# Banded attention in quarters of the TensorE array, three share transposes for two heads, and the second block's weights loaded early

## The chip, the cores and the metric

One core of a Trainium2 chip. The metric is device microseconds for one launch of the whole program, the median of several runs. Lower is better.

## The reference

Two blocks run one after the other on x of shape (2, 2048, 256), all in f32. The first is a gated delta rule with an average beside it; the change touches only its queues, its memory and its end. Its normed output, x_norm, goes in as x to the second:

```python
# two layers, each:
h = shift_token(x)                       # right half of the features moved one token on
q, k, v = split(h @ wqkv, 3)             # 8 heads of 64
q = l2norm(q) * qs; k = l2norm(k) * ksc; q, k = rotary_xpos(q, k)
# local attention: windows of 128 queries, each sees its own window and the one before (256 keys)
mask = (i < j) | (i > j + WINDOW) | (j == -1)      # WINDOW = 128
attn = softmax(where(mask, -big, 8 * q @ k.T))
x = x + (attn @ v) @ wo
h = shift_token(x)
h = (h - mean(h)) / sqrt(var(h) + 1e-5) * lg + lb
a, g = split(h @ w1 + b1, 2)             # 682 hidden
x = x + (a * gelu(g)) @ w2 + b2
```

Then out = layernorm(x_norm + x). A query sees at most 129 keys, those from 128 tokens back up to itself. A block of 64 queries therefore reaches over 192 keys; the kernel before computes all 256 of the two windows for all 128 queries and masks.

## The kernel before

**Delta block.** `delta_layer` runs 16 windows of 128 tokens for both batches. Each engine has its own queue of pieces: projections (P), front (F), doublings (D) and end (E), for different windows in one step. The order of the pieces within a step is a string of letters for each engine (`ORDER_PE`, `ORDER_DVE`, `ORDER_ACT`, `ORDER_POOL`). SyncE stores each normed window to memory (`store`). At its end SyncE waits for all stores, the block of code closes, and another small block lets GpSimd clear every semaphore that the delta block held.

**Setup.** `setup` is a block of code of its own, between the two. SyncE loads wqkv, wo, w1, w2 and the rotary table for both layers, ScalarE's queue loads the rotary scales, GpSimd builds the mask. TensorE multiplies w1 by the layernorm's offset lb, in matmuls with one moving column, for a bias; VectorE and GpSimd fold the layernorm's gain lg into w1 and pack the last 42 hidden columns into `w1tail`.

**Attention and MLP block.** `ffn_layers` has 64 units: 2 layers x 16 windows x 2 batches. A step of every engine's queue takes three units at once: `mlp` for unit n, `att` for n+1, `frt` (front: projection, norm, rotation, transposes) for n+2. The order of the pieces in a step is written out by hand for each engine (`step`), and waits are on semaphores (`Signal`), one count for each use. For a unit the pieces are:

- front: `rows_in` (GpSimd copies x to `xw`), `xT_turn`, `xT_out`, `project` 0 to 2 (q, k, v), `squares`, `norm_sum`, `by_cos`, `by_sin`, `roots`, `rot_sum`, `scaled`, `qk_turn` 0 and 1, `qT_out`, `kT_out`, `v_out`. `tables_in` makes the unit's rotary table. `kT` and `V` hold two windows; `carry_k` and `carry_v` copy the new one to the old one's place.
- attention, by groups g of two heads: `scores` part 0 and 1 (TensorE, four heads each, even heads on rows 0 to 63 into bank S[0], odd heads on rows 64 to 127 into S[1]), `row_max` g (mask and maximum), `exponents` g, `shares` g, `probs_turn` g (transposes the shares into bank T), `probs_out` g (copies T to `ET[g]`), `attend` 0 and 1 (into bank O), `oT_out`.
- MLP: `out_project`, `residual`, `shift_down`, `yT_out`, `shift_back`, `stats`, `stats_shifted`, `rstd_of`, `normed`, `z_turn`, `zT_out`, `hidden`, `gelu` 0 and 1, `gated` 0 and 1, `down` 0 and 1, `finish`. In layer 1 `finish` also adds x_norm and takes statistics, and GpSimd's `last_norm` makes the output.

TensorE's queue of a step before the change:

```python
do(att, scores, 0); do(mlp, out_project); do(frt, xT_turn); do(mlp, shift_down); do(att, scores, 1)
do(mlp, shift_back); do(frt, project, 0); do(att, probs_turn, 0); do(frt, project, 1); do(mlp, z_turn)
do(att, probs_turn, 1); do(mlp, hidden, 0, 1); do(mlp, hidden, 0, 0); do(att, probs_turn, 2)
do(frt, project, 2); do(att, attend, 0); do(mlp, hidden, 1, 0); do(mlp, hidden, 1, 1)
do(att, probs_turn, 3); do(frt, qk_turn, 0); do(mlp, down, 0); do(mlp, down, 1); do(frt, qk_turn, 1)
do(att, attend, 1)
```

In the trace one f32 matmul of the kernel stands as two passes (two weight loads and two MATMUL rows) and one transpose as one pass: `scores` part 0, four matmuls, is x8.

## Time and profile before

| | us |
|---|---|
| median of 3 runs | 2426.29 |
| lowest, highest | 2419.15, 2427.78 |
| the profiled execution, its own time | 2424.13 |
| its span, first to last instruction | 2422.3 |
| mean granted TensorE clock | 0.961 of full |

The profiled execution's time is 1.8 us more than its span and 2.2 us under the median. Busy shares of the span: TensorE 91%, its weight loads 73%, VectorE 70%, ScalarE and GpSimd 50% each. The span has three stretches: the delta block up to 793 us, the setup up to 853 us, and the attention and MLP block for the rest. A busy share says how full an engine is in a stretch; what a change is worth is read from the order of time in one step.

### The profile page before, as it was taken

What the parts mean: (1) busy time and instruction counts of PE and PEld (TensorE: products, weight loads), DVE (VectorE), ACT (ScalarE), POOL (GpSimd) and SP (SyncE); (2) the same over time, 40 slices, a digit from 0 to 9 for tenths busy, and PEclk for the clock granted to TensorE, in tenths of its full rate; (3) what the DMA queues carried; (4) which work ended last, traced back from release to release, by engine and by line L of the source; (5) the groups of instructions that cost most, each with busy time, mean ns of one, the idle gap of its engine ahead of it and who ended that gap; (6) DMA issues with size and microseconds to landing.
All of it is one profiled execution on the core that took longest, in us unless ns stands there. A gap on an engine that the chain in (4) does not pass through costs nothing.

```text
span 2422.3 us, 51811 instructions
## 1 busy us (share of the span) xinstructions
PE 2201.4 (91%) x15089; PEld 1757.9 (73%) x15089; DVE 1700.8 (70%) x5026; ACT 1219.0 (50%) x3278; POOL 1215.9 (50%) x1802
## 2 busy tenths in 40 slices
PE   4799999999988569999999999999999999999997
PEld 4688888888877537777777777777777777676765
DVE  3588888888985046767676766667676767777774
ACT  3455555565542025555555555555555555555553
POOL 0545645645544145454454545455555656565653
PEclk9799999999999579999999999999999999999999
DMA  3000000000000500000000000000000000000000
GB/s 96 1 6 6 10 5 5 10 5 5 10 6 10 182 5 1 0 0 0 0 0 0 0 0 0 0 1 6 13 10 13 9 13 9 13 9 13 9 13 9
DMA packets 28454, 30.40 MB, mean 13 GB/s; under 512 B 5353, under 2 KB 27207, under 8 KB 28359
## 3 DMA queue, kind: packets, MB, share of 16 engines
q1 hardware_dynamic: 26632, 28.88, 3.6%
q8 instruction: 59, 0.97, 0.2%
q10 hardware_dynamic: 1728, 0.26, 0.1%
q14 instruction: 35, 0.29, 0.0%
HBM read 20.75 MB, written 8.39 MB: 12 GB/s over the span
## 4 chain that ended last, share of the span: by engine, by line
PE 57%; issue 3%; POOL 2%; DVE 1%; POOLq 0%; DVEq 0%; ACT 0%
PE f_H L1322 13%; PE f_H L1334 7%; PE f_F L1228 7%; PE f_F L1229 7%; PE f_O L1280 5%; PE f_T L1264 5%; PE f_S L1253 4%; PE f_H L1289 3%; PE f_F L1238 2%; PE f_H L1325 1%; POOL f_rstd L1727 1%; PE f_H L1302 1%; DVE f_x L1439 1%; PE f_H L1296 1%; PE f_H L1309 1%
## 5 line engine op out<-in xcount | busy, mean ns | idle before, releaser
L1322 PE MATMUL f_H<-f_zT,r_w 128*128 128x128 f32 x2560 | 331.6, 283 | 2.4 <-ACT f_gel L1607 1.2
L1322 PEld LDWEIGHTS f_H<-f_zT,r_w 128*128 128x128 f32 x2560 | 302.2, 193 | 24.9 <-issue 10.6
L1412 DVE CUSTOM_DVE_ANT_0 f_masked<-r_mask,f_S 128x256 f32<-128x256 f32 x512 | 189.1, 415 | 125.2 <-PE f_S L1253 122.4
L1667 POOL TENSOR_TENSOR f_rot<-f_rc,f_rs 128x512 f32<-128x512 f32 x128 | 162.9, 1273 | 224.7 <-DVE f_rs L1399 221.5
L1579 ACT ACTIVATE f_E<-f_masked,f_nmax 128x256 f32<-128x256 f32 x512 | 255.1, 502 | 40.8 <-DVE f_nmax L1412 39.4
L1432 DVE COPY f_ET<-f_T 128x512 f32<-128x512 f32 x256 | 174.5, 682 | 74.8 <-PE f_T L1264 74.6
L1661 POOL TENSOR_TENSOR f_rn<-f_rf,r_nhalf 128x8 f32<-128x8 f32 x128 | 213.7, 1670 | 10.7
L1228 PE MATMUL f_F<-r_wqkv,f_xT 128*128 128x512 f32 x384 | 199.9, 603 | 1.3 <-DVE f_rs L1399 0.8
L1229 PE MATMUL f_F<-r_wqkv,f_xT 128*128 128x512 f32 x384 | 197.9, 597 | 0.0
L1425 DVE TENSOR_SCALAR f_E<-f_E,f_rsum 128x256 f32<-128x256 f32 x512 | 189.8, 412 | 9.1
L1334 PE MATMUL f_H<-r_w,r_uT 128*128 128x256 f32 x768 | 176.5, 380 | 0.7 <-ACT f_gel L1611 0.5
L648 DVE SCALAR_TENSOR_TENSOR a_conv<-a_pre,a_cw,a_conv 128x256 f32<-128x256 f32 x288 | 148.7, 570 | 18.6 <-ACT a_prem L794 18.6
L1264 PE MATMUL f_T<-r_ident,f_E 128*128 128x128 f32 x1024 | 155.6, 275 | 5.2 <-DVE f_E L1425 2.5
L1264 PEld LDWEIGHTS f_T<-r_ident,f_E 128*128 128x128 f32 x1024 | 119.2, 141 | 51.4 <-issue 48.2
L1334 PEld LDWEIGHTS f_H<-r_w,r_uT 128*128 128x128 f32 x768 | 141.1, 190 | 17.3 <-issue 1.0
L1280 PEld LDWEIGHTS f_O<-f_ET,f_V 128*64 128x64 f32 x2048 | 109.2, 137 | 59.5 <-issue 59.5
L1253 PE MATMUL f_S<-f_kT,f_qT 64*128 64x256 f32 x1024 | 147.1, 406 | 2.0 <-DVE f_nmax L1412 1.2
L1706 POOL TENSOR_SCALAR f_ve<-f_mv 128x1 f32<-128x1 f32 x64 | 14.9, 233 | 258.5 <-DVE f_mv L1456 258.5
L1674 POOL TENSOR_TENSOR f_qk<-f_rot,f_rn 128x512 f32<-128x512 f32 x128 | 133.4, 1042 | 19.4 <-POOL f_rn L1661 13.3
L1229 PEld LDWEIGHTS f_F<-r_wqkv,f_xT 128*128 128x128 f32 x384 | 73.8, 192 | 93.3 <-issue 93.3
L1280 PE MATMUL f_O<-f_ET,f_V 128*64 128x128 f32 x2048 | 140.1, 279 | 0.0
L554 PE MATMUL a_Q<-a_G,a_T 128*128 128x128 f32 x768 | 122.1, 289 | 19.2 <-DVE a_G L722 18.0
(231 smaller groups left out, 5297.9 us busy)
## 6 DMA issues: line engine op xcount, KB each, us to landing
x_norm<-r_X SPq DMA_DIRECT2D x32, 128.0 KB, 1.7
f_xn<-x_norm SPq DMA_DIRECT2D x32, 128.0 KB, 2.1
out_dram<-f_y SPq DMA_DIRECT2D x32, 128.0 KB, 1.7
r_X<-in_x_dram SPq DMA_DIRECT2D x2, 1792.0 KB, 11.1
r_wqkv<-in_wqkv_dram SPq DMA_DIRECT2D x1, 3072.0 KB
r_w<-in_w_dram SPq DMA_DIRECT2D x2, 1364.0 KB, 11.9
r_rope<-in_rope_dram SPq DMA_DIRECT2D x1, 2048.0 KB
r_w<-in_w_dram SPq DMA_DIRECT2D x2, 640.0 KB
```

Source lines behind the costliest of these rows:

```text
L1228: pe.matmul(bank[:], xT[b][:, 0, 1:W + 1], wqkv[:, l, 0, part * INNER:(part + 1) * INNER], start=True, stop=False)
L1229: pe.matmul(bank[:], xT[b][:, 1, 0:W], wqkv[:, l, 1, part * INNER:(part + 1) * INNER], start=False, stop=True)\
L1253: mm = pe.matmul(S[e][:, j * 256:(j + 1) * 256], qT[rows, c, :], kT[b][rows, c, :, :].rearrange("p a k -> p (a k)"), start=True, stop=True)
L1264: mm = pe.transpose(T[:, (2 * j + a) * W:(2 * j + a + 1) * W], E[g % 2][:, j, a * W:(a + 1) * W], ident[:])
L1280: mm = pe.matmul(O[64 * e:64 * e + 64, c * W:(c + 1) * W], V[b][:, a, h * DH:(h + 1) * DH], ET[2 * part + e][:, j, a, :], start=(a == 0), ...
L1322: mm = pe.matmul(bank[:, i * W:(i + 1) * W], w1[:, l, k, cols], zT[:, k, :], start=(k == 0), stop=(k == 1))
L1334: mm = pe.matmul(H0[:, 0:D], uT[:, c, :], w2[:, l, c, :], start=(c == 0), stop=(c == NU - 1))
L1412: low = dve.tensor_tensor_reduce(masked[g % 2][:, j, :], mask[:, window, :], S[g % 2][:, j * 256:(j + 1) * 256], 1.0, 3e38, ALU.add, ALU.m ...
L1425: share = dve.tensor_scalar(E[g % 2][:, j, :], E[g % 2][:, j, :], rsum[:, h:h + 1], None, ALU.mult)
L1432: dve.tensor_copy(ET[g][:].rearrange("p j a k -> p (j a k)"), T[:]).then_inc(eT_ready.sem, 1)
L1579: e = act.activation(E[g % 2][:, j, :], masked[g % 2][:, j, :], ACT.Exp, scale=-1.0, bias=nmax[:, h:h + 1], accum_out=psum_e[:, h:h + 1])
L1661: pool.tensor_tensor(rn[:, part, :], rf[:, part, :], nhalf[:, 0:FH], ALU.pow).then_inc(rn_ready.sem, 1)
```

## The change

1. **Scores in quarters.** Queries 0 to 63 and 64 to 127 of a window become separate matmuls against 192 keys (`BAND`). Each uses 64 rows and 64 columns of the array. For one pair of heads: two matmuls of 192 columns, two of 128 and two of 64, where there were two of 256. Where the 192 keys would wrap, the band is kept in an order that puts the 128 keys that both kinds of half share into a full 128 columns.
2. **Three transposes.** Two heads' shares, 2 x 192 columns, are transposed as three blocks of 128 where there were four. Mask, `masked`, `E`, `ET` shrink from 256 to 192 columns a head.
3. **Attend in two kinds.** `attend_wide` meets the 128 shared keys (64 moving columns for each half of the queries, all rows), `attend_narrow` the other 64 keys (64 rows, 64 columns of the array). A copy `Vs` of v, by ScalarE (`v_ahead`, `v_shift`), brings these keys to the right rows.
4. **Layernorm's gain and offset** are applied in `zT_out`, which moves from ScalarE (one copy) to VectorE (two instructions from the bank), so the fold of w1 and the matmuls for the bias go, and with them `setup`.
5. **Weights early.** The delta block's front tiles are freed before the program of the block is written, and layer 0's weights lie in their place. SyncE loads them (`load_front`) and GpSimd fills the masks (`fill`) and clears the spent semaphores when the last window's front is over. Layer 1's weights are loaded at the start of the second block. All stores are waited for by VectorE in the second block. The block that cleared all semaphores goes.
6. **Orders.** All four `ORDER_` strings of the delta block, and the hand-written orders of the second. Two waits on `C_ready(w - 1, b, NLEV - 1)` are added in the doublings.

```diff
-        ORDER_PE = "EDDEEDEEPDDPDPEDPPDPDDDDPDDFEDDEDFDDEDEDFDDFDFDFD"
-        ORDER_POOL = "DPDDDEDFDDDFDPDEDDFFF"
+        ORDER_PE = "DEDEEDDDPPDPDEPPDDEPDDEPDDFDDEDDFDEEDDEDFDDFDFDDF"
+        ORDER_POOL = "PPDDDFDDDEDDFDDFDEFFD"
...
+                if w == NW - 1 and fill:
+                    fill()
                 step(w, w % 2)
...
+            def fill():
+                front_over(pool)
+                pool.memset(t["mask"][:], 0.0).then_inc(filled, 1)
...
+                for old in old_signals:
+                    pool.sem_clear(old)
...
-            with sp.Fori(0, NW) as w:
+            load_small(sp, a, t)
+            with sp.Fori(0, NW - 2) as w:
                 for b in range(B):
                     store(w, b)
-            sp.wait_ge(stored, 16 * UNITS)
+            front_over(sp)
+            load_front(sp, a, t)
+            for w in (NW - 2, NW - 1):
+                for b in range(B):
+                    store(w, b)
...
             for j in range(2):
                 c = 2 * part + j
-                for e in range(2):
-                    rows = slice(64 * e, 64 * e + 64)
-                    mm = pe.matmul(S[e][:, j * 256:(j + 1) * 256], qT[rows, c, :],
-                                   kT[b][rows, c, :, :].rearrange("p a k -> p (a k)"), start=True, stop=True)
+                for k in range(2):
+                    for half in range(2):
+                        for e in range(2):
+                            wide, narrow = (0, W) if e == 0 else (HW, 0)
+                            if half == e:
+                                if k == 1:
+                                    continue
+                                at, key, size = 0, half * HW, BAND
+                            else:
+                                at, key, size = ((wide, half * W, W), (narrow, HW + (1 - half) * HW, HW))[k]
+                            rows = slice(64 * e, 64 * e + 64)
+                            mm = pe.matmul(S[e][half * HW:(half + 1) * HW, j * BAND + at:j * BAND + at + size],
+                                           qT[rows, c, half * HW:(half + 1) * HW],
+                                           kT[b][rows, c, :, :].rearrange("p a k -> p (a k)")[:, key:key + size],
+                                           start=True, stop=True)
...
+            shares = E[g % 2][:].rearrange("p j k -> p (j k)")
+            for i in range(3):
+                mm = pe.transpose(T[:, i * W:(i + 1) * W], shares[:, i * W:(i + 1) * W], ident[:])
...
+        def attend_wide(l, w, b, part):
+            for c in (2 * part, 2 * part + 1):
+                for half in range(2):
+                    for e in range(2):
+                        h = 2 * c + e
+                        pe.matmul(O[64 * e:64 * e + 64, c * W + half * HW:c * W + (half + 1) * HW],
+                                  V[b][:, half, h * DH:(h + 1) * DH], ET[c][:, 2 * e, half * HW:(half + 1) * HW],
+                                  start=(c == 0 and half == 0), stop=False, skip_group_check=True)
+        def attend_narrow(l, w, b, part):
+                        rows = slice(HW * e, HW * (e + 1))
+                        values = Vs[b][rows] if half != e else V[b][rows, 1 - e]
+                        mm = pe.matmul(O[64 * e:64 * e + 64, c * W + half * HW:c * W + (half + 1) * HW],
+                                       values[:, h * DH:(h + 1) * DH], ET[c][rows, 1, half * HW:(half + 1) * HW],
+                                       start=False, stop=True, skip_group_check=True)
...
+        def zT_out(l, w, b):
+            dve.wait_ge(*h1_full(n, 1))
+            for k in range(2):
+                out = dve.tensor_scalar(zT[:, k, :], H1[:, k * W:(k + 1) * W], ln[:, 0, l, k:k + 1], ln[:, 1, l, k:k + 1],
+                                        ALU.mult, ALU.add)
```

The queues of a step after the change, as written (VectorE's `row_max` g now waits for both banks of scores):

```text
TensorE: att scores 0, mlp out_project, att scores 1, mlp shift_down, frt xT_turn, mlp shift_back, att probs_turn 0,
  frt project 0, att probs_turn 1, mlp z_turn, frt project 1, mlp hidden (0,0), (0,1), frt project 2, mlp hidden (1,0), (1,1),
  att probs_turn 2, frt qk_turn 0, mlp down 0, att probs_turn 3, frt qk_turn 1, mlp down 1, att attend_wide 0, 1, attend_narrow 0, 1
VectorE: row_max 0, 1, residual, stats, shares 0, stats_shifted, probs_out 0, shares 1, normed, row_max 2, norm_sum 0, zT_out,
  row_max 3, by_cos 0, by_sin 0, norm_sum 1, by_cos 1, probs_out 1, shares 2, gated 0, by_sin 1, shares 3, probs_out 2, gated 1,
  probs_out 3, finish
ScalarE: exponents 0, yT_out, xT_out, exponents 1, squares 0, v_ahead, exponents 2, squares 1, exponents 3, gelu 0, gelu 1,
  qT_out, v_out, kT_out, v_shift, oT_out
GpSimd: tables_in, rows_in, carry_x, rstd_of, roots 0, rot_sum 0, roots 1, scaled 0, rot_sum 1, scaled 1, carry_y, carry_v,
  carry_k, last_norm (layer 1)
```

## Rows read from the trace of the kernel before

**Rows 1.** The page, the chain that ended last, by engine.

```profile
PE 57%; issue 3%; POOL 2%; DVE 1%; POOLq 0%; DVEq 0%; ACT 0%
```

**Rows 2.** Busy time of each engine by stretch (delta block, setup, second block).

```profile
60.00:800.00 740.00, 651.11 (x4922) 596.60 (x4922) 603.46 (x1481) 383.82 (x1110) 374.49 (x649) 0.94 0.02 7
800.00:840.00 40.00, 25.30 (x116) 24.67 (x116) 1.11 (x2) 0.00 (x0) 7.06 (x9) 0.50 0.77 268
...
1000.00:2380.00 1380.00, 1335.80 (x8923) 994.15 (x8922) 975.01 (x3158) 739.96 (x1912) 747.87 (x1015) 1.00 0.02 6
```

**Rows 3.** Timeline from the delta block's end to the second block's start.

```profile
792.46 0.41 DVE L773 TENSOR_SCALAR r_X<-a_xs,a_mv,a_rstd 128x256 f32<-128x256 f32 x1 [0.81 <-POOL a_rstd L1006]
...
804.53 0.09 POOL L153 MEMSET s_one<- 1x1 f32 x1 [12.11 <-POOLq L1852]
...
853.56 0.10 POOL L1734 MEMSET f_yT<- 128x1 f32 x1 [2.44 <-issue]
...
855.72 0.40 POOL L1645 COPY f_xw<-r_X 128x256 f32<-128x256 f32 x1
...
856.22 0.66 PE L1218 MATMUL f_F<-r_ident,f_xw 128*128 128x128 f32 x2 [9.73 <-POOL f_xw L1645]
```

**Rows 4.** Timeline of TensorE over one step of layer 0 (start, busy, group).

```profile
1500.01 0.38 PE L1309 MATMUL f_H<-r_ident,f_z 128*128 128x128 f32 x2
...
1500.87 3.84 PE L1322 MATMUL f_H<-f_zT,r_w 128*128 128x128 f32 x32
1504.54 0.60 PE L1264 MATMUL f_T<-r_ident,f_E 128*128 128x128 f32 x4
...
1512.92 0.60 PE L1238 MATMUL f_F<-r_ident,f_qk 128*128 128x128 f32 x4
1513.45 1.09 PE L1280 MATMUL f_O<-f_ET,f_V 128*64 128x128 f32 x16
1514.50 1.14 PE L1253 MATMUL f_S<-f_kT,f_qT 64*128 64x256 f32 x8
1515.57 2.00 PE L1289 MATMUL f_H<-r_wo,f_oT 128*128 128x256 f32 x8
...
1518.47 0.33 PE L1296 MATMUL f_H<-r_ident,f_x 128*128 128x128 f32 x1 [0.69 <-DVE f_x L1439]
...
1523.83 0.38 PE L1309 MATMUL f_H<-r_ident,f_z 128*128 128x128 f32 x2
```

**Rows 5.** Groups by line and shape, 1000 to 2350 us (count | busy, mean ns | idle).

```profile
L1412 DVE CUSTOM_DVE_ANT_0 f_masked<-r_mask,f_S 128x256 f32<-128x256 f32 x450 | 166.2, 415 | 97.8 <-PE f_S L1253 95.2
L1432 DVE COPY f_ET<-f_T 128x512 f32<-128x512 f32 x228 | 155.4, 682 | 60.9 <-PE f_T L1264 60.9
...
L1554 ACT ACTIVATE f_V<-f_F 128x512 f32<-128x512 f32 x57 | 34.9, 612 | 2.4 <-PE f_F L1229 2.4
...
L1464 DVE TENSOR_SCALAR f_z<-f_H,f_mv,f_rstd 128x128 f32<-128x128 f32 x56 | 22.3, 399 | 0.0
```

**Rows 6.** Timeline of GpSimd in a step of layer 1.

```profile
2014.53 0.61 POOL L1700 COPY f_V<-f_V 128x512 f32<-128x512 f32 x1 [2.62 <-PE f_O L1280]
...
2016.41 1.24 POOL L1731 TENSOR_SCALAR f_y<-f_ysum,f_mv,f_rstd 128x256 f32<-128x256 f32 x1 [0.30 <-POOL f_rstd L1727]
...
2017.71 0.40 POOL L1645 COPY f_xw<-r_X 128x256 f32 x1
```

**Rows 7.** Timeline of TensorE in the same step of layer 1.

```profile
1999.81 0.38 PE L1309 MATMUL f_H<-r_ident,f_z 128*128 128x128 f32 x2
...
2018.17 0.44 PE L1218 MATMUL f_F<-r_ident,f_xw 128*128 128x128 f32 x2 [0.80 <-POOL f_xw L1645]
...
2023.75 0.38 PE L1309 MATMUL f_H<-r_ident,f_z 128*128 128x128 f32 x2
```

**Rows 8.** Timeline of GpSimd as the last window's doublings begin.

```profile
742.94 0.79 POOL L989 COPY a_Sx<-a_R 128x256 f32<-128x256 f32 x2
748.03 0.40 POOL L989 COPY a_R<-a_Sx 128x256 f32<-128x256 f32 x1 [4.29 <-DVE a_Sx L727]
```

More of the change, by code:

```diff
@@ L292, in delta_layer @@
[L292 removed]
+        emat = each("emat", [P, D], fb)
+        kb = each("kb", [P, D], fb)
         tT = by_pair("tT", [P, 2, 3, P])
@@ L407, in as_next, with front_over, pairs @@
             return run.rearrange("p (q t x) -> p t q x", t=t, x=s)
+        front.close()
+        ffn_weights(nc, outer, t)
+        loaded0, small_loaded, filled = t["loaded0"], t["small_loaded"], t["filled"]
+        t["stored"] = stored
+        def front_over(eng):
+            for b in range(B):
+                eng.wait_ge(*fam_full(NW - 1, 1 + b))
+                eng.wait_ge(*em_ready(NW - 1, b))
+            eng.wait_ge(*est_ready(NW - 1))
         block = ctx.enter_context(nc.Block())
-        def pairs(eng, projections, averages, products, doublings, end, order, looped=True):
+        def pairs(eng, projections, averages, products, doublings, end, order, looped=True, fill=None):
             def step(w, g):
@@ L1191, in do, with layers @@
             piece(*unit, *part)
-    def layers(eng, step):
+    def layers(eng, step, ready=None):
         step(None, None, (0, 0, 0))
@@ L1203, in layers @@
             more = l < DEPTH - 1
+            if more and ready:
+                ready()
             step((l, NW - 1, 0), (l, NW - 1, 1), (l + 1, 0, 0) if more else None)
```

498 lines of the change are left out of this document (241 added, 257 removed).

## The prediction

> **What bounds the kernel now.** I first read the page's chain of what ended last: 57% of the span is TensorE's own work and 3% time that nothing explains [rows 1]. The table by stretch then says where. In the second block TensorE is busy for 1335.8 of 1380 us, VectorE for 975, ScalarE 740, GpSimd 748; in the delta block TensorE 651 and VectorE 603 of 740; in the setup nothing is full, and the clock is granted at 0.50, its lower level of 1.2 GHz [rows 2]. The third view is the timeline between the blocks: the last write of the delta block ends at 792.87, the first matmul of the second starts at 856.22, 63.4 us later. 12.1 us of that is GpSimd's queue before the setup's first instruction (stores landing, two changes of block, the clearing of semaphores), 49 us the setup [rows 3].
>
> The fourth view is TensorE's timeline over one step: z_turn to z_turn takes 1523.83 - 1500.01 = 23.82 us in layer 0 [rows 4] and 23.94 in layer 1 [rows 7]. Prices from it [rows 4]: two transposes are busy 0.38, four 0.60, so one is 0.11 and the last has a tail of 0.27. Hidden: 32 passes from 1500.87 to 1504.54, 0.115 each, with 128 weight columns and 128 moving. Attend: (1.09 - 0.27) / 15 = 0.055 a pass, half of what 128 columns take, so the two column halves run at once. Scores: 8 passes of 256 columns in 1.07; one after the other they would take 8 x 0.215 = 1.72, in pairs 0.86, so the two row halves run at once too, and 0.21 is lost at the edge. The qk transposes before attend take 0.53 for 0.44 of work, attend 1.05 for 0.88, scores 1.07 for 0.86: each change between the whole array and a divided one costs about 0.2 (estimate from these three). There are 7 in a step.
>
> **The change, part by part, in a step of layer 0.**
> - Transposes of shares: 16 to 12, 4 x 0.11 = -0.44.
> - Scores: each part is two head pairs x two passes, and the longest quarter of the array streams 192 columns (0.161) in place of 256 (0.215): 4 x 0.054 x 2 parts = -0.43; the quarters that stream 128 and then 64 load once more, +0.03. Sum -0.40, if four quarters run at once. The trace has halves by rows and halves by columns at once, each alone, never four quarters. Bounds: 0.65 us a part (all at once) and 24 passes x 0.055 = 1.32 (no denser than the densest start of passes seen). I take the first: both kinds of half are in the rows.
> - Attend: 32 passes become 64, all with 64 weight columns and 64 moving columns. Moving 64 takes 0.054; loading 64 is half of hidden's 0.115, about 0.06. In pairs 32 x 0.06 = 1.92 to 1.98 against 32 x 0.055 = 1.75: +0.24. Bounds: +0 and, if no denser than 0.055, 64 x 0.055 - 1.75 = +1.77.
> - Changes of the array's division: into wide, wide to narrow, none to the next step's scores 0, out of it, into scores 1, out of it: 5 against 7, -0.40.
> - Waits: shift_down waits 0.69 for the residual [rows 4]. Scores 1 now stands between out_project and shift_down and covers that. In its place shift_back, with only xT_turn's 0.22 ahead of it, waits about 0.3 for ScalarE's yT, and out_project, behind shorter scores, about 0.1 for oT; the first probs_turn's new wait for shares replaces an old one at hidden, +0.1. Sum -0.15.
>
> Together -1.15 us, 32 steps: **-37 us**.
>
> VectorE gets shorter: eight row maxima of 256 columns (415 ns) lose 64 columns, four copies of 512 (682 ns) lose 128; the slope between 256 and 512 is 1 ns a column, so -0.5 and -0.5. zT_out adds two like L1464 (399 ns, 0.33 apart), +0.7 [rows 5]. ScalarE gains two copies (612 ns each) [rows 5] and loses about 0.5 in the exponents and the 0.38 of zT. Neither is full: TensorE hides them, and without that cover they would cost their own length, 0.7 us a step at most.
>
> **A step of layer 1.** Here it is GpSimd that is late. From the copy of V (2014.53) over last_norm's y (ends 2017.65) to xw (ends 2018.11), 3.6 us, and TensorE waits 0.80 for it [rows 6, 7]. After the change the same chain also holds carry_k (0.65, like carry_v's 0.61 and its gap) and tables_in (0.7): 0.65 + 0.70 - 0.12 (carry_x, now behind) longer, 4.9 us. It starts 0.35 after attend's end, so xw stands at 5.3 after the start of scores 0. TensorE's own way there: scores 0.76, wait 0.12, out_project 1.91, scores 0.85, shift_down 0.2: 3.84. So it waits 1.4, of which 0.35 stood as other waits in layer 0: 23.82 - 1.15 + 1.1 = 23.77 against 23.94, 30 steps: **-5 us**. Bounds: 22.7 (chain hidden) to 24.1.
>
> **Between the blocks.** The 63.4 us become one change of block (GpSimd's 2.4), 2.7 from there to the first matmul as now, and tables_in ahead of xw, 0.7: 5.8, a gain of 57.6. Layer 0's weights must be there: all of both layers moved in about 40 us at 0.77 of the DMA engines [rows 2]; half of it, some 20 us, is issued once the last window's front is over, near 745, and 48 us are left. It is hidden; without that cover 20. Layer 1's loads lie under 760 us of layer 0. The cost is `fill`: GpSimd's queue stops ahead of the last window's doublings. Estimate: 18 memsets, selects and copies of 0.1 to 0.8, about 7 us, and 46 clears; 124 clears took at most 12.1 less 5, so 0.055 each, 2.5. In the queue behind it is the first C copy (742.94), on which TensorE's next level waits; GpSimd's next call is at 748.03 [rows 8]. So 9.5 us against 4.3 of idle: +5, bounds 0 and 10. Net **-53 us**.
>
> **Delta block.** All four orders change. TensorE idles 89 of 740 us there [rows 2], which bounds a gain; a loss has no row. I take 0, and -12 to +12 as bounds (an eighth of the idle).
>
> Sum: -37 - 5 - 53 = -95 on the execution's own 2424.1 (span 2422.3), 2329; the median lies 2.2 above it: **2331 us**.
>
> A rule that speaks against this: the Trainium skill, "TensorEngine Tiling (Array Packing)", Restrictions and Gotchas, says different row tiles cannot access the same PSUM bank at once. No trace here has row halves in one bank: scores puts them in S[0] and S[1]. attend_narrow's row halves both write bank O, on different partitions. By that rule, read strictly, the third rival below holds.
>
> **Rivals.**
> 1. The array takes passes no faster than attend now, one per 0.055. Then scores are 2 x (1.32 - 0.86) = +0.92, attend +1.77, with -0.44 - 0.40 - 0.15: +1.7 a step, 62 steps +105, less 53: 2478, slower. For it: no row has passes denser. Against: they start in pairs already, so 0.055 is half a pass's own 0.11. It decides at (53 + 12) / 62 = +1.05 a step.
> 2. Only the 64-column passes of attend keep 0.055 each, scores run in quarters: -1.15 - 0.24 + 1.77 = +0.4 in layer 0 and, as attend's end starts GpSimd's chain, +1.3 in layer 1: -53 + 13 + 39, 2425, no change.
> 3. Only attend_narrow runs one pass after another: 32 x 0.055 against 0.98, +0.8 a step: 2381.
> 4. GpSimd's chain in layer 1 is hidden after all: another -0.95 x 30: 2303.
> 5. Weights late or an idle-bound tail: the gain between the blocks falls by 20: 2351.
>
> **How the numbers follow.** Chances: forecast (2315 to 2350) 0.55, rival 4 0.12, rival 5 or a worse delta order 0.10, rival 3 0.09, rival 2 0.06, rival 1 0.08. 2295 to 2385 holds 0.86 less what errors in the delta block push out. 0.5% is 12 us, about what a measurement of this kernel tells from no change. Faster: forecast and rivals 3, 4, 5, 0.86; same: rival 2, 0.06; slower: rival 1, 0.08.
>
> **What would show it.** Step length in layer 0 near 22.7 and in layer 1 near 23.8; scores x24 in about 0.65 plus the edge, attend in two groups x32 of about 1 us each; no 0.69 wait at shift_down; TensorE's wait for xw near 1.4 in layer 1; the first matmul of the second block about 6 us after the delta block's last write, itself near 798. Passes of 64 columns that start 0.055 apart one by one would make it wrong; so would a delta block that is longer by more than 12 us.

## The result and the profile after the change

The changed kernel takes **2319.16 us** (median of 4 runs, 2315.96 to 2321.43) against 2425.47 for the kernel before on the same chip (2419.15 to 2427.78): ratio **0.9565** [0.9543, 0.9586]. The forecast was 2331 in a range of 2295 to 2385. The sum of its parts was -95 us and the spans of the profiled executions show -105.6 (2422.3 to 2316.7); that the total is this near hides two misses of opposite sign. Where the time went, from the rows below:

| stretch | before | after | measured | forecast |
|---|---|---|---|---|
| delta block, to its last write | 792.87 | 768.82 | -24.1 | +5 |
| from there to the second block's first matmul | 63.35 | 5.46 | -57.9 | -57.6 |
| second block, to the end | 1566.1 | 1542.4 | -23.7 | -42 |

The page's chain of what ended last [rows 1]: less of it is TensorE's own work (57% to 49%), and more is GpSimd's (2% to 5%), ScalarE's and VectorE's. In this view "issue" is time in which an engine waited for nothing that the profile shows.

```profile
PE 49%; issue 5%; POOL 5%; ACT 3%; DVE 3%; POOLq 1%; DVEq 0%; ACTq 0%
```

The second block by windows [rows 2] (us, then busy time with instructions of PE, PEld, DVE, ACT, POOL; granted clock, DMA share, GB/s). In 1380 us TensorE is busy 20.7 us less than before, ScalarE 50 more.

```profile
900.00:2280.00 1380.00, 1315.06 (x12585) 998.97 (x12584) 984.58 (x3322) 789.63 (x1999) 756.12 (x1026) 1.00 0.02 6
```

Timeline between the blocks [rows 3]: the last write, one change of block (2.40 us), GpSimd's own start, xw, first matmul. Nothing in it waits for weights.

```profile
768.41 0.41 DVE L679 TENSOR_SCALAR r_X<-a_xs,a_mv,a_rstd 128x256 f32<-128x256 f32 x1 [0.81 <-POOL a_rstd L913]
...
770.78 0.10 POOL L1736 MEMSET f_yT<- 128x1 f32 x1 [2.40 <-issue]
...
773.62 0.40 POOL L1647 COPY f_xw<-r_X 128x256 f32<-128x256 f32 x1
...
774.28 0.66 PE L1171 MATMUL f_F<-r_ident,f_xw 128*128 128x128 f32 x2 [8.23 <-POOL f_xw L1647]
```

What that cost GpSimd's queue in the delta block [rows 8]: `fill` runs from 713.14, with 6.5 us of memsets and selects, then 3.55 us in which its queue clears semaphores, 10 us in all (forecast 9.5).

```profile
713.14 0.74 POOL L918 MEMSET r_mask<- 128x768 f32 x1
...
719.49 0.15 POOL L940 MEMSET r_mask<- 64x64 f32 x1
723.19 0.76 POOL L896 COPY a_Sx<-a_R 128x256 f32<-128x256 f32 x2 [3.55 <-issue]
```

TensorE over a step of layer 0 [rows 4]. Here and below a step is z_turn to z_turn. Steps alternate between 23.09 and 23.50 us, as the program's loop jumps back after every second one; in the kernel before they are 23.79 and 23.81.

```profile
1207.06 1.15 PE L1243 MATMUL f_O<-f_ET,f_V 128*64 128x64 f32 x32
1208.14 0.27 PE L1257 MATMUL f_O<-f_ET,f_V 64*64 64x64 f32 x1
1208.15 0.27 PE L1257 MATMUL f_O<-f_ET,f_Vs 64*64 64x64 f32 x1
1208.25 0.22 PE L1257 MATMUL f_O<-f_ET,f_V 64*64 64x64 f32 x1
1208.26 0.27 PE L1257 MATMUL f_O<-f_ET,f_Vs 64*64 64x64 f32 x2
...
1209.01 0.32 PE L1216 MATMUL f_S<-f_kT,f_qT 64*64 64x128 f32 x1
...
1211.99 0.89 PE L1216 MATMUL f_S<-f_kT,f_qT 64*64 64x192 f32 x24
1212.88 0.33 PE L1274 MATMUL f_H<-r_ident,f_x 128*128 128x128 f32 x1
...
1213.80 0.33 PE L1280 MATMUL f_H<-r_ident,f_yT 128*128 128x128 f32 x1 [0.33 <-ACT f_yT L1601]
1214.43 0.55 PE L1229 MATMUL f_T<-r_ident,f_E 128*128 128x128 f32 x3 [0.30 <-DVE f_E L1412]
...
1228.99 1.22 PE L1312 MATMUL f_H<-r_w,r_uT 128*128 128x256 f32 x4
1230.15 1.15 PE L1243 MATMUL f_O<-f_ET,f_V 128*64 128x64 f32 x32
1232.45 0.89 PE L1216 MATMUL f_S<-f_kT,f_qT 64*64 64x192 f32 x24
...
1240.51 0.44 PE L1287 MATMUL f_H<-r_ident,f_z 128*128 128x128 f32 x2 [0.25 <-DVE f_z L1451]
```

These rows show the following. Scores x24 last 0.89 from 1211.99 to the next group, so (0.89 - 0.22) / 23 = 0.029 us a pass, four quarters at once. Attend_wide takes 1.08 and attend_narrow 0.87, counted to the first pass of the next scores, beside which its last three passes start. Three transposes of shares take 0.33 to the next group where four took 0.44, the 0.11 each that was summed. Shift_down no longer waits 0.69. New are the waits of shift_back (0.33), the first probs_turn (0.30) and, every second step, z_turn (0.25). The last four passes of `down` take 1.16. Where the loop jumps back, attend_wide to scores 0 is 2.30 (1230.15 to 1232.45) where it was 1.95 (1207.06 to 1209.01).

A step of layer 1, GpSimd [rows 6] and then TensorE's wait for it [rows 7]. The chain from V to xw's end takes 4.80 us (forecast 4.9), TensorE waits 1.13 or 0.85 for it (1.4).

```profile
1911.52 0.61 POOL L1702 COPY f_V<-f_V 128x512 f32<-128x512 f32 x1 [4.50 <-PE f_O L1257]
1912.07 0.61 POOL L1696 COPY f_kT<-f_kT 128x512 f32<-128x512 f32 x1
...
1915.16 0.73 POOL L1654 TENSOR_TENSOR f_tab<-r_rope,r_scales 128x256 f32<-128x256 f32 x1
1915.84 0.48 POOL L1647 COPY f_xw<-r_X 128x256 f32 x1
```
```profile
1916.38 0.44 PE L1171 MATMUL f_F<-r_ident,f_xw 128*128 128x128 f32 x2 [1.13 <-POOL f_xw L1647]
```

The groups of [rows 5] after: a row maximum is 351 ns (415), a copy of ET 552 (682); both are shorter by what their columns gave.

```profile
L1398 DVE CUSTOM_DVE_ANT_0 f_masked<-r_mask,f_S 128x192 f32<-128x192 f32 x512 | 155.1, 351 | 155.9 <-PE f_S L1216 155.9
...
L1419 DVE COPY f_ET<-f_T 128x384 f32<-128x384 f32 x256 | 141.3, 552 | 55.8 <-PE f_T L1229 54.3
```

### The profile page after: what moved, and what is told of

Read it like the earlier page. It is cut to its first block, busy times and chain, and to the rows that moved or that the text cites. A ratio compares the mean times of both kernels' runs of the same rounds, so it can differ in the third digit from the quotient of the medians.

```text
span 2316.7 us, 59779 instructions
## 1 busy us (share of the span) xinstructions
PE 2098.8 (91%) x18784; PEld 1694.5 (73%) x18784; DVE 1690.1 (73%) x5146; ACT 1260.6 (54%) x3342; POOL 1220.0 (53%) x1810
## 4 chain that ended last, share of the span: by engine, by line
PE 49%; issue 5%; POOL 5%; ACT 3%; DVE 3%; POOLq 1%; DVEq 0%; ACTq 0%
PE f_H L1300 13%; PE f_H L1312 8%; PE f_F L1181 6%; PE f_F L1182 6%; PE f_O L1243 3%; PE f_O L1257 3%; PE f_T L1229 3%; PE f_F L1191 2%; PE f_S L1216 2%; ACT L1586 2%; PE f_H L1303 1%; PE f_H L1287 1%; POOL f_rstd L1711 1%; ACT f_E L1586 1%; POOL f_kT L1696 1%
## 5 line engine op out<-in xcount | busy, mean ns | idle before, releaser
L1398 DVE CUSTOM_DVE_ANT_0 f_masked<-r_mask,f_S 128x192 f32<-128x192 f32 x512 | 155.1, 351 | 155.9 <-PE f_S L1216 155.9
L1586 ACT ACTIVATE f_E<-f_masked,f_nmax 128x192 f32<-128x192 f32 x512 | 228.2, 448 | 8.3 <-DVE f_nmax L1398 5.9
L1412 DVE TENSOR_SCALAR f_E<-f_E,f_rsum 128x192 f32<-128x192 f32 x512 | 208.6, 449 | 9.1
L1300 PEld LDWEIGHTS f_H<-f_zT,f_w 128*128 128x128 f32 x1280 | 157.9, 196 | 34.1 <-DVE f_zT L1458 17.1
L1419 DVE COPY f_ET<-f_T 128x384 f32<-128x384 f32 x256 | 141.3, 552 | 55.8 <-PE f_T L1229 54.3
L1300 PEld LDWEIGHTS f_H<-f_zT,r_w 128*128 128x128 f32 x1280 | 154.9, 192 | 30.8 <-issue 15.3
L1300 PE MATMUL f_H<-f_zT,f_w 128*128 128x128 f32 x1280 | 160.0, 282 | 3.3 <-DVE r_uT L1468 1.7
L1300 PE MATMUL f_H<-f_zT,r_w 128*128 128x128 f32 x1280 | 155.4, 277 | 0.0
L458 PEld LDWEIGHTS a_Q<-a_G,a_T 128*128 128x128 f32 x768 | 101.5, 193 | 37.7 <-issue 34.5
L1216 PE MATMUL f_S<-f_kT,f_qT 64*64 64x192 f32 (+2 forms) x3072 | 116.7, 279 | 4.5 <-DVE f_nmax L1398 1.6
```

Source lines behind the costliest of these rows:

```text
L458: mm = pe.matmul(Q[b][:, f * P:(f + 1) * P], T[b][:, f, :], G[b][:, f, :], start=True, stop=True)
L1216: mm = pe.matmul(S[e][half * HW:(half + 1) * HW, j * BAND + at:j * BAND + at + size], qT[rows, c, half * HW:(half + 1) * HW], kT[b][rows, ...
L1300: mm = pe.matmul(bank[:, i * W:(i + 1) * W], w1[l][:, k, cols], zT[:, k, :], start=(k == 0), stop=(k == 1))
L1398: low = dve.tensor_tensor_reduce(masked[g % 2][:, j, :], mask[:, window, j, :], S[j][:, (g % 2) * BAND:(g % 2 + 1) * BAND], 1.0, 3e38, ALU ...
L1412: share = dve.tensor_scalar(E[g % 2][:, j, :], E[g % 2][:, j, :], rsum[:, h:h + 1], None, ALU.mult)
L1419: dve.tensor_copy(ET[g][:].rearrange("p i k -> p (i k)"), T[:, 0:3 * W]).then_inc(eT_ready.sem, 1)
```

## Experiments

Twelve more kernels were measured, each beside the kernel before, whose median lay between 2421 and 2426 us. Step lengths are means over a layer, from the profiled execution. Differences in us below are against the 2319.2 of the changed kernel, beside which the kernel before took 2425.5; as that comparison moves by up to 4 us from one measurement to another, differences of a few us rest on the step lengths.

| run | us | ratio to before, 95% | step, layer 0 | step, layer 1 |
|---|---|---|---|---|
| before | 2425.5 | 1 | 23.76 | 23.90 |
| changed kernel | 2319.2 | 0.9565 [0.9543, 0.9586] | 23.24 | 23.70 |
| orders of the delta block as before | 2343.8 | 0.9659 [0.9631, 0.9687] | 23.22 | 23.69 |
| before, with the new orders | 2393.1 | 0.9871 [0.9846, 0.9896] | 23.76 | 23.90 |
| down's last pass over 128 rows | 2309.5 | 0.952 [0.9496, 0.9545] | 23.03 | 23.50 |
| quarters apart | 2338.8 | 0.9654 [0.9618, 0.969] | 23.70 | 23.72 |
| narrow split | 2339.4 | 0.9665 [0.9633, 0.9698] | 23.55 | 23.99 |
| scores 1 late | 2364.0 | 0.9756 [0.972, 0.9793] | 23.24 | 25.16 |
| project 0 first | 2417.9 | 0.997 [0.9954, 0.9987] | 24.46 | 25.63 |
| the same, VectorE turned too | 2397.2 | 0.9906 [0.9873, 0.9939] | 24.06 | 24.86 |
| project between the turns | 2422.2 | 0.9997 [0.9979, 1.0015] | 24.35 | 25.72 |
| xw first | 2301.5 | 0.9498 [0.9463, 0.9534] | 23.18 | 23.17 |
| table early | 2308.1 | 0.9537 [0.9504, 0.957] | 22.86 | 23.68 |
| all that helps | 2273.7 | 0.9392 [0.936, 0.9424] | 22.65 | 22.76 |

### The delta block: orders and fill, each alone

```diff
-        ORDER_PE = "DEDEEDDDPPDPDEPPDDEPDDEPDDFDDEDDFDEEDDEDFDDFDFDDF"
+        ORDER_PE = "EDDEEDEEPDDPDPEDPPDPDDDDPDDFEDDEDFDDEDEDFDDFDFDFD"
...
```
This is the changed kernel with the four orders of the kernel before.

> The changed kernel with the four old orders of the delta block's pieces, nothing else. The delta block of the changed kernel ended at 768.8 us, 24 earlier than before, where I had forecast 5 later. Theory A: the 24 us are the new orders. Then it ends near 793 to 798 (the fill's 5 on top), and the time is 2319 + 24 to 29 = 2343 to 2348. Theory B: the 24 us come from what else changed there (memory places, semaphores freed early, two more waits): then it still ends near 769 and the time stays at 2319.

And the kernel before with the four new orders, and a wait more on C where the new order needs it:
```diff
                     for b in range(B):
                         dve.wait_ge(*q_full(w, b, 2 + 2 * i))
+                        if i == 0:
+                            dve.wait_ge(*C_ready(w - 1, b, NLEV - 1))
```

> The kernel before with the four new orders and the two added waits on C_ready, nothing else. Theory A (the orders alone): the delta block ends near 792.9 - 24 - 5 = 764 and the time falls from 2425 to about 2396 to 2401. Theory B: it stays at 2425 within 5.

The delta block's last write, in the first and then in the second run:

```profile
798.54 0.41 DVE L679 TENSOR_SCALAR r_X<-a_xs,a_mv,a_rstd 128x256 f32<-128x256 f32 x1 [0.81 <-POOL a_rstd L913]
```
```profile
759.63 0.41 DVE L775 TENSOR_SCALAR r_X<-a_xs,a_mv,a_rstd 128x256 f32<-128x256 f32 x1 [0.81 <-POOL a_rstd L1009]
```

With the two profiles that makes a square of the last write's ends: old orders 792.87 without and 798.95 with `fill`, new orders 760.04 and 768.82. The orders are worth -32.8 and -30.1 us in these profiles, `fill` with what stands beside it +6.1 and +8.8. One of the four is not typical of its kernel: the profile with the old orders and `fill` is of an execution of 2348.3 us, 4.5 above the median. By medians the orders give 32.5 us in the kernel before (2425.6 to 2393.1) and 24.6 in the changed one (2343.8 to 2319.2). So they are worth 25 to 33 us, and what `fill` costs is known no better than as 0 to 10 (an estimate: each profile moved to its kernel's median gives 0.1 with the old orders and 9.6 with the new). The first is the term that the prediction took as 0 between -12 and +12; the second was priced at +5 with bounds 0 and 10, and lies there. Between the two blocks of the second run the 63 us stand as before, and the steps of both layers are those of the kernel before.

Where the 33 us of the kernel before and its copy with new orders lie is seen in the windows, from one window's write to the next (by the start of the first batch's write). The first ends at 160.8 with the old orders and at 153.4 with the new (7.4 us). The next 13 take 576.3 us with the old (most 43.5 each, but five of them 44.7 to 47.6) and 555.3 with the new (42.1 to 42.9, every one). The last two take 54.1 and 49.7. Two windows of the kernel before, a short one and the long one behind it, the stretch of the long one in which its clock is lowest, and a window of its copy with the new orders:

```profile
250.00:293.50 43.50, 39.89 (x319) 36.84 (x320) 38.87 (x96) 25.02 (x73) 23.65 (x42) 1.00 0.02 7
293.50:341.00 47.50, 43.99 (x318) 40.89 (x319) 38.73 (x96) 25.38 (x73) 23.86 (x42) 0.89 0.02 6
...
306.00:312.00 6.00, 5.34 (x26) 5.36 (x26) 3.87 (x12) 2.84 (x6) 0.40 (x1) 0.50 0.00 0
```
```profile
239.00:281.70 42.70, 38.96 (x320) 36.28 (x319) 38.57 (x96) 24.95 (x73) 25.11 (x42) 1.00 0.02 7
```

The same instructions run in all three. (A row of this view has the window, its length, the busy time and the number of instructions of TensorE, its weight loads, VectorE, ScalarE and GpSimd, then the granted clock.) The long window is 4 us longer because the granted clock falls from 2.4 to 1.2 GHz for some 10 us of it (0.64 in 300 to 306, 0.50 in 306 to 312), after 6.5 us in which TensorE had been busy for 5.57. At full clock the 13 windows of the old orders would take 13 x 43.5 = 565.5, so the clock cost about 11 us and closer packing gives the other 10. Both profiles with the old orders have such long windows (44.8, 46.0, 47.6), both with the new have none. Among windows 2 to 13 of the two old-order profiles every one of 44.8 us or more holds a stretch at 1.2 GHz, about 3 us of it in those near 45, 7 in those near 46 and 10 in those near 47.7, and the shorter ones hold none. The number of such stretches differs between executions: the second old-order profile takes 582 us for the 13 windows, 6 more than the first. That fits the spread of the times, 16 us for the kernel before and 10 for the changed kernel with the old orders, against 4 and 5.5 with the new. One exception belongs to this: the fourteenth window has a low stretch in all four profiles, and with the new orders it is no longer than the others (42.1). Which of the moved pieces keeps the clock up wasn't tried. The 12 us that the prediction set as a bound, an eighth of TensorE's idle time, missed both parts. The clock's part could not be in it at all: in the stretch at 0.50 above TensorE counts as busy for 5.34 of 6 us, with 26 instructions where the next 6 us hold 56.

### Layer 0: what kept 0.6 us a step

The forecast took 1.15 us off the step, the changed kernel 0.5.

```diff
-                mm = pe.matmul(H0[:, 0:D], uT[0:rows_of(c), c, :], w2[l][0:rows_of(c), c, :], start=(c == 0), stop=(c == NU - 1))
+                mm = pe.matmul(H0[:, 0:D], uT[:, c, :], w2[l][:, c, :], start=(c == 0), stop=(c == NU - 1))
```
(the rows of w2's last block below the 43 used are set to 0 once)

> The changed kernel with the last matmul of down over all 128 rows (w2's missing rows set to zero first) where it had 43. In the changed kernel's trace the four passes of down 1 take 1.153 us to the next group, where 4 x 0.216 and one change to attend make 0.96. Theory A: 43 rows put the array into a division of 64 rows, one more change of about 0.2 us a step: 64 steps, 13 us less, 2306; in layer 1, where the wait for xw starts from attend's end, it comes too. Theory B: the row count changes nothing and the time stays at 2319 within 4.

Measured -9.6 us, -0.21 a step in layer 0 and -0.20 in layer 1. In this run `down`'s last four passes end 0.96 after they begin, not 1.16, though they cover more rows:

```profile
1228.73 1.03 PE L1314 MATMUL f_H<-r_w,r_uT 128*128 128x256 f32 x4
1229.69 1.15 PE L1245 MATMUL f_O<-f_ET,f_V 128*64 128x64 f32 x32
```

The kernel before ran these passes over all 128 rows too, so the 43 rows came in with the change; the list of changes does not name them and the sum had no term for them. The prediction counted five changes of division a step, and theory A calls this a sixth. The trace supports half of that. In the changed kernel the four passes and attend_wide start 0.22, 0.31, 0.32 and 0.31 us apart, with all rows 0.22, 0.22, 0.22 and 0.31. The way into the 43 rows costs 0.09, the way out to attend nothing more than from 128 rows, and the other 0.10 stands between the two 43-row passes, which no change of division explains.

The price of a change between two divided forms:

```diff
             do(att, attend_wide, 0)
-            do(att, attend_wide, 1)
             do(att, attend_narrow, 0)
+            do(att, attend_wide, 1)
             do(att, attend_narrow, 1)
```

> The changed kernel with attend in the order wide 0, narrow 0, wide 1, narrow 1 in place of wide 0, wide 1, narrow 0, narrow 1. Same passes; the array changes its division three times inside attend in place of once. Theory A (a change of division costs about 0.2 us whichever two divisions it is between, as the prediction took it): +0.4 us a step in layer 0, and in layer 1 too, where attend's end starts GpSimd's chain: 2319 + 62 x 0.4 = 2344. Theory B (between two divided forms the change costs what the profile shows between wide and narrow, 0.152 us from the last wide pass to the first narrow one against 0.030 between two passes, so 0.12): +0.24 a step, 2319 + 62 x 0.24 = 2334. A third way: attend's second half no longer waits for all shares, so it starts sooner and nothing is lost: 2319.

Measured +20.2 us: +0.31 a step in layer 0, +0.29 in layer 1, for two changes more. That is 0.15 each, between theory A's 0.2 and theory B's 0.12; the third way, that nothing is lost, falls.

Then the waits for yT, the shares and z:

```diff
         def oT_out(l, w, b):
             n = n_of(l, w, b)
+            act.activation(early[:], ident[:, 0:1], ACT.Exp)
             act.wait_ge(*o_full(n, 1))
```

> The changed kernel with one instruction added to ScalarE's queue: an exponential of one column, put ahead of the copy oT, so that the table of the exponential is loaded in the 2.06 us in which ScalarE waits for attend, and not behind the row maxima, where the load stands at 1211.30 and takes 1.28 us. Theory A (the waits that TensorE still has in layer 0, 0.33 us for yT at shift_back, 0.30 for the shares at probs_turn 0 and 0.25 in every other step at z_turn, all come from that load, since exponents 0, yT and exponents 1 stand behind it): the shares come 0.4 us sooner, yT 0.3, and a step of layer 0 is 0.4 to 0.7 us shorter than 23.24, 22.7; layer 1, which waits for xw, gains under 0.2: 2319 - 32 x 0.5 - 30 x 0.1 = 2300, range 2293 to 2308. Theory B (those waits are set by TensorE's own queue and VectorE's: scores 1, shift_down and the statistics behind them, so that an earlier exponential only waits elsewhere): within 0.1 us a step, 2314 to 2321.

Measured -11.0 us: -0.37 a step in layer 0, -0.02 in layer 1. What TensorE waits for between 1000 and 1400 us (us in total, times, longest), in the changed kernel:

```profile
PE f_T L1229 <- DVE f_E L1412: 5.0, 17, 0.3
PE f_H L1280 <- ACT f_yT L1601: 4.5, 17, 0.3
PE f_H L1287 <- DVE f_z L1451: 2.3, 9, 0.3
```
and with the table loaded ahead of oT:
```profile
PE f_H L1288 <- DVE f_z L1452: 3.3, 9, 0.4
```

Two of the three waits are gone and the third has grown from 2.3 to 3.3, so that one does not come from the load. For the other two theory A holds, just short of its range (0.37 a step for 0.4 to 0.7, 2308.1 for 2293 to 2308): 11.8 us of waits in 17 steps, 0.69 a step, became 0.19, and 0.37 of the 0.50 reached the step. The load is seen in ScalarE's timeline of the changed kernel, 1.28 us behind the row maxima, after a wait of 1.29, with 2.06 us of idle time ahead of oT in which it fits:

```profile
1209.42 0.60 ACT L1594 ACTIVATE f_oT<-f_O 128x512 f32<-128x512 f32 x1 [2.06 <-PE f_O L1257]
1211.30 1.28 ACT L1586 ACT_TABLE_LOAD   x1 [1.29 <-DVE f_nmax L1398]
```

### Four quarters at once, and how

```diff
-            for j in range(2):
-                c = 2 * part + j
-                for k in range(2):
-                    for half in range(2):
-                        for e in range(2):
+            for e in range(2):
+                for half in ((0, 1), (1, 0))[e]:
+                    for j in range(2):
+                        c = 2 * part + j
+                        for k in range(2):
```

> The changed kernel with the loops of scores turned: all passes of one quarter of the array stand together, then those of the next, in place of passes that go round the four quarters. Same passes, same data. Theory A (the gain of the quarters is that neighbours in the queue lie in different quarters and run at once; passes are taken in order, so two of one quarter run one after the other): a quarter streams 2 x 192 columns in two passes each, 768 columns at 0.84 ns, 0.645 us, and four of them 2.6 us where scores x24 now take 0.70 inside: +1.9 us a part, +3.7 a step, less what waits elsewhere (about 0.3): 2319 + 62 x 3.4 = 2530, range 2480 to 2560. Theory B (passes of different quarters are matched whatever their order, or the 29 ns between starts is a cost of issue alone): scores stay at 0.7 to 0.9 a part and the time within 10 us of 2319.

Measured +19.6 us: +0.46 a step in layer 0 and +0.02 in layer 1. Scores x24 last 1.29 in place of 0.89:

```profile
1005.07 1.29 PE L1216 MATMUL f_S<-f_kT,f_qT 64*64 64x192 f32 x24
```

Both theories fall. In strict order the part would take 2.6 us; it takes 1.22 to the next group. In the trace's records the first 192-column pass of the first quarter starts at 1005.071 and the first 128-column pass of the next quarter at 1005.085, although three more passes of the first quarter stand between them in the queue. Two quarters thus run side by side even when written apart, four only when written in turn (starts at 999.523, 999.530, 999.536 and 999.543 in the changed kernel). The gain of writing them in turn is 0.3 to 0.4 us a part, of which layer 0's step gets 0.46 for the two. That layer 1 is no longer for it says that its step is not set by this stretch of TensorE at all: its wait for xw shrinks from 0.96 to 0.30 us a step (5.1 us in 17 steps) and takes the loss up.

### Layer 1: GpSimd's chain

```diff
-            do(frt, tables_in)
             do(frt, rows_in)
+            do(mlp, carry_v)
+            do(mlp, carry_k)
+            do(frt, tables_in)
             do(frt, carry_x)
...
-            do(att, carry_v)
-            do(att, carry_k)
```

> The changed kernel with one edit in GpSimd's queue: carry_v and carry_k move from the end of the step to behind rows_in of the next, and tables_in behind them, so that in layer 1 last_norm and xw stand first after the copy V of attend's end. Theory A (in layer 1 the step's length is set by GpSimd's chain from attend's end to xw, 4.9 us, which holds carry_v 0.61, carry_k 0.65 and tables_in 0.7): xw comes 1.5 to 1.9 us sooner, TensorE's wait of about 1.1 at xT_turn goes, and a step of layer 1 is 0.8 to 1.1 us shorter than 23.75, layer 0 the same: 2319 - 30 x 0.95 = 2291, range 2285 to 2300. Theory B (the wait for xw is worth little, as the next wait, z_turn for normed or probs_turn for shares, stands right behind it): layer 1 gains under 0.3 a step, 2310 to 2319. If carry_v and carry_k are then late for the next window's attend or scores, the step is longer instead.

Measured -17.6 us: layer 1's step goes from 23.70 to 23.17, that of layer 0 from 23.24 to 23.18. TensorE's waits between 1700 and 2100 us, changed kernel:

```profile
PE f_F L1171 <- POOL f_xw L1647: 16.4, 17, 1.1
PE f_H L1287 <- DVE f_z L1451: 2.3, 9, 0.3
```
and with xw first:
```profile
PE f_T L1229 <- DVE f_E L1412: 5.5, 18, 0.3
PE f_H L1280 <- ACT f_yT L1601: 3.5, 18, 0.2
PE f_H L1287 <- DVE f_z L1451: 2.3, 9, 0.3
```

The mechanism of theory A is there, its price isn't (2301.5 for 2285 to 2300, 0.53 a step for 0.8 to 1.1): the wait for xw (0.96 a step) is gone, and half of it is given back at once to the waits that layer 0 has. Layer 1 becomes as long as layer 0.

### The order of TensorE's queue behind the scores

```diff
-            do(att, scores, 1)
-            do(mlp, shift_down)
             do(frt, xT_turn)
+            do(mlp, shift_down)
+            do(att, scores, 1)
             do(mlp, shift_back)
```

> The changed kernel with one edit in TensorE's queue: xT_turn, shift_down, scores 1, shift_back, the order of the kernel before, in place of scores 1, shift_down, xT_turn, shift_back. Theory A (the move of scores 1 is what took away the wait of 0.69 us at shift_down): xT_turn of 0.3 us is all that stands ahead of shift_down, so the wait comes back at 0.4 to 0.7 us, shift_back's wait of 0.33 goes since scores 1 covers it, and a step of layer 0 is 0.1 to 0.5 us longer than 23.3; in layer 1 xT_turn waits for xw first, about 0.9 us more, and holds scores 1 behind it: 24.2 to 24.8 in place of 23.75. Time 2319 + 32 x 0.3 + 30 x 0.8 = 2353, range 2335 to 2370. Theory B (the wait was only moved, from shift_down to shift_back, and GpSimd's chain in layer 1 doesn't start from anything in this stretch): both layers within 0.1 us of the changed kernel, 2313 to 2325.

Measured +44.8 us, all of it in layer 1 (25.16 a step). In layer 0 shift_down waits again (11.0 us in 17 steps, 0.65 each) and the step stays the same, as shift_back and the first probs_turn wait no more: there the wait was only moved, as in theory B, and A's 0.1 to 0.5 falls. In layer 1 xT_turn waits 2.08 for xw and holds scores 1 behind it, and with scores 1 the row maxima, the exponentials and the shares. That is theory A's mechanism, at 1.46 a step where it had 0.8. The total of 2364 lies in A's range by these two misses of opposite sign.

```profile
1915.52 0.43 PE L1171 MATMUL f_F<-r_ident,f_xw 128*128 128x128 f32 x2 [2.08 <-POOL f_xw L1647]
...
1915.99 0.89 PE L1216 MATMUL f_S<-f_kT,f_qT 64*64 64x192 f32 x24
```

So what the move of scores 1 is worth in the changed kernel is not the 0.69 of shift_down but the 45 us of layer 1, where GpSimd's chain had become longer. The prediction did not price that.

Three runs on the 0.30 for the shares, which project 0 could cover:

```diff
-            do(att, probs_turn, 0)
             do(frt, project, 0)
+            do(att, probs_turn, 0)
             do(att, probs_turn, 1)
```

> The changed kernel with TensorE's project 0 put ahead of probs_turn 0. In layer 0 probs_turn 0 waits 0.3 for shares. Theory A: that wait is new by the order alone; project 0 covers it, and 0.2 to 0.4 us a step go in layer 0 and layer 1: 2319 - 13 to -25 = 2294 to 2306. Theory B: project 0 has to wait itself for xT, which ScalarE makes behind exponents 0 and yT, so the wait only changes its name and the time stays within 6 of 2319.

```diff
+            do(att, shares, 1)
+            do(mlp, normed)
             do(att, probs_out, 0)
-            do(att, shares, 1)
-            do(mlp, normed)
```
(VectorE's queue, on top of the edit above)

> The changed kernel with project 0 ahead of probs_turn 0 in TensorE's queue, as in the run that made each step 1.2 to 1.8 us longer, and now also probs_out 0 behind shares 1 and normed in VectorE's queue. Theory A (that run was slow because probs_out 0 held shares 1 and normed behind it in VectorE's queue, while it waited for transposes that had moved behind project 0): with both moved the loss goes, TensorE no longer waits 0.30 for shares at probs_turn 0, and the step of layer 0 is between 22.9 and 23.4; 2300 to 2325. Theory B (the loss lies in something else, probs_turn 0 itself being late for the copies and attend): it stays near 24.5 and 25.6 a step, 2400 or more.

```diff
-            do(att, probs_turn, 0)
             do(frt, project, 0)
+            do(att, probs_turn, 0)
+            do(frt, project, 1)
             do(att, probs_turn, 1)
             do(mlp, z_turn)
-            do(frt, project, 1)
```
(TensorE's queue alone)

> The changed kernel with TensorE's order project 0, probs_turn 0, project 1, probs_turn 1, z_turn in place of probs_turn 0, project 0, probs_turn 1, z_turn, project 1. The runs that put project 0 ahead and left the two probs_turn side by side lost 1.2 us a step in layer 0, with TensorE waiting 1.35 us in front of probs_turn 1. Theory A (there is one bank T: probs_turn 1 needs the copy of the first transposes out of it, and the shares of pair 1, and what covers that round trip of 1.7 us over VectorE is the 1.72 us of a project between the two): with project 1 between them the wait in front of probs_turn 1 is gone or below 0.2 us; but z_turn now has nothing behind it that covers VectorE's zT_out, so hidden waits 0.7 to 1.2 us for zT: a step of layer 0 23.7 to 24.3, time 2340 to 2385, between the changed kernel and the run with the two side by side (2418). Theory B (project 0 itself must not be late, as the chain from its result over the squares and the rotation to the qk transposes is the long one): the wait at probs_turn 1 is gone as well, but the time shows in front of qk_turn, or the step stays at 24.4 and the time at 2410 or more.

All three lose: +98.7, +78.1 and +103.0 us. TensorE's waits between 1000 and 1400 us, in that order:

```profile
PE f_T L1229 <- DVE f_E L1412: 21.6, 16, 1.4
```
```profile
PE f_T L1229 <- DVE f_ET L1419: 20.2, 16, 1.4
```
```profile
PE f_H L1300 <- DVE f_zT L1458: 21.5, 16, 1.3
```

About the same wait, 1.35, 1.26 and 1.34 us a step, stands each time at the next place where VectorE is needed. In the first and third run VectorE sits 1.57 us in front of the copy of the first transposes, with shares 1, `normed`, the next row maxima and zT_out behind it:

```profile
1120.21 0.56 DVE L1419 COPY f_ET<-f_T 128x384 f32<-128x384 f32 x1 [1.57 <-PE f_T L1229]
```

With that copy moved back (second run), the second probs_turn waits for it, as there is one bank T. Theory A of the last run saw the wait leave probs_turn 1, but expected 0.7 to 1.2 in front of `hidden` and 2340 to 2385 us; it is 1.34 in front of `hidden` and 2422; theory B had the length right (24.35 for 24.4, 2410 or more) but not the place. Both theories of the first run fell. Of the second, A fell with 2397 for 2300 to 2325; B (2400 or more, probs_turn 0 itself being late) is the nearer. The order of VectorE's queue is worth 21 of the 99 us by the medians; this kernel's runs spread from 2383 to 2404, and its step lengths are of the fastest. What the three have in common is that probs_turn 0 comes 1.7 us later, behind project 0. So it has to be early, 0.30 us of waiting included. Whether that is for the bank T or for the work behind it in VectorE's queue was not separated.

### All that helps, together

The edits of down, xw first and the table, and exponents 1 ahead of yT in ScalarE's queue. The last of them was not measured in a kernel of its own.

> All that the runs have shown to help, together: down's last pass over all 128 rows (measured -0.2 us a step), carry_v, carry_k and tables_in behind rows_in in GpSimd's queue (layer 1 -0.53 a step), the exponential's table loaded ahead of the copy oT, and exponents 1 ahead of yT and xT in ScalarE's queue. If the three add up: 2319 - 10 - 18 = 2291, and 0.5 to 0.7 us a step less in both layers, since nothing waits for xw any more: 2291 - 62 x 0.6 = 2254, range 2245 to 2270. If the waits hide one another (the next wait in the chain is VectorE's for the statistics): 2275 to 2292.

Measured **2273.7 us**, 45.5 less than the changed kernel, ratio to before 0.9392 [0.936, 0.9424]. Steps of 22.65 and 22.76: the single gains of layer 0 (0.21, 0.05, 0.37) sum to 0.63 and 0.59 came; in layer 1 0.20 + 0.53 + 0.02 = 0.75 and 0.94 came. That the early table pays there once xw is in time is likely, and so is a part of exponents 1; no run tells them apart. The total lies 4 us above the range forecast for full addition and 1 under the one for gains that hide one another. What TensorE still waits for between 1700 and 2100 us:

```profile
PE f_H L1290 <- DVE f_z L1454: 3.3, 9, 0.4
PE f_T L1232 <- DVE f_E L1415: 2.8, 9, 0.3
```

## Why the forecast held, and where it did not

- **Between the blocks**: right, -57.9 for -57.6. The weights were hidden, the setup is gone, the way to the first matmul is 5.46 us (5.8). `fill` took 10 us of GpSimd (9.5) and cost 6.1 or 8.8 by the profiles, 0 to 10 with the spread of the runs (5).
- **Delta block orders**: wrong. The step that took 0 with bounds of -12 and +12 failed: the orders give 25 to 33 us. Of the 33, 11 are the clock's in the 13 windows, 10 come of denser windows, and 12 lie before the first window's end and in the last two.
- **Four quarters at once**: right. Scores x24 take 0.67 inside (0.65), attend 1.95 (1.99); rivals 1 and 2, passes 0.055 apart, would have shown 1.32 and 3.5. The first attend_narrow passes, of different row halves, all in bank O, start 0.01 apart in pairs, and all 32 start within 0.93 (1.8 one by one), so rival 3 is out too. By the Trainium skill, "TensorEngine Tiling (Array Packing)", Restrictions and Gotchas, row tiles cannot use one PSUM bank at once; the measurement decides, and in these rows they did, on different partitions.
- **Layer 0's step**: the direction right, the size not: -0.5 where -1.15 was summed. What the sum lacked is the two 43-row passes, 0.21 by their own run. The 0.15 that a change of division inside attend costs, for 0.2, goes the other way and is small. Mis-sized were the waits: 0.69 left shift_down, but 0.26 at shift_back, 0.29 at probs_turn and 0.14 at z_turn came in, 0.69 in all, where the sum had -0.15 net. The z_turn wait was not in the sum. With the loop's jump (0.35 later every second step, 0.17 a step, its cause not tried) 0.21 + 0.15 + 0.17 is 0.53 of the 0.6 missed.
- **Layer 1's step**: the mechanism right, the size in part by luck. It is 23.70 (forecast 23.77, before 23.90), chain 4.80 (4.9; the prediction's own terms give 3.58 + 0.65 + 0.70 - 0.12 = 4.81), wait 0.96 (1.4). The 43-row passes cost this step 0.20 as well, which the sum lacked; without them it is 23.50, 0.27 under the forecast, so another term was too large by about as much. That GpSimd's chain sets the step and not TensorE's scores is shown twice: 0.3 to 0.4 us a part more in the scores cost layer 1 nothing, and moving 2 us of copies out of the chain gave 0.53. Rival 4 is that case: had the chain been hidden, 0.95 a step was priced, and 0.53 is what it gives.
- **Total**: 2319 for 2331, because the miss in the delta block (-29 against the forecast) and the one in the second block (+18) partly cancel. To that extent the nearness of the total is luck.

## What to carry to other kernels

A new order of several queues deserves its own wide bounds even where the bottleneck engine reads 88% busy, as TensorE did in the delta block (651 of 740 us). List the lengths of the repeated windows, and read the granted clock in those that are longer, as a busy share hides both. When a wait is taken away, list the next waits of the same queue and what they hang on. Here taking away the waits for xw (0.96) and for the shares and yT (0.55) paid about half and two thirds of their length; the latter came from one table load of 1.28 us that fitted into idle time one place earlier. The first user of a single bank can be urgent: delaying probs_turn 0 cost a step of layer 0 four times the wait that the move was to cover.

## What the hardware showed that was not expected

- A matmul over 43 of 128 rows, two passes behind full ones, costs 0.21 us more than the same over 128 rows with zeros in the rest.
- A change between the 128*64 and 64*64 forms costs about 0.15 us (two more a step gave 0.29 to 0.31). The Trainium skill, "TensorEngine Tiling (Array Packing)", Key Properties, says that changing the mode drains the engine; the rows agree, with 0.152 us between the last wide and the first narrow pass where two passes are 0.030 apart.
- Passes of 64x64 quarters start 0.029 to 0.030 us apart on average, and a pass of the next quarter can start ahead of three passes of the first that stand before it in the queue.
- Two multiplications of the shares on VectorE take 0.55 us as a pair, but the pair that runs while GpSimd forms f_rot takes 1.59 (last kernel, VectorE, then GpSimd). It is so in each step: in the changed kernel all 62 single multiplications that run beside f_rot take 1.35 to 1.37 us, while none of the 126 beside f_rn or the 62 beside f_qk alone takes over 0.33 (a few beside the copies and f_tab take up to 0.79); f_rot itself takes 1.27 in both kernels, before and changed. No run moved either of them, so that GpSimd is the cause is likely and not shown:

```profile
1217.08 1.59 DVE L1415 TENSOR_SCALAR f_E<-f_E,f_rsum 128x192 f32<-128x192 f32 x2
```
```profile
1217.05 1.28 POOL L1673 TENSOR_TENSOR f_rot<-f_rc,f_rs 128x512 f32<-128x512 f32 x1 [0.53 <-DVE f_rs L1387]
```
